# The mask product of the second attention over 128 partitions instead of one

## Chip, cores and metric

One core of a Trainium2 chip. The time is the device time of one execution in microseconds (us). Engines: TensorE (PE; its weight loads are listed as PEld), VectorE (DVE), ScalarE (ACT), GpSimd (POOL), SyncE (SP, which here only issues transfers).

## What is computed

Two layers, each an attention to a context of 77 rows and a feed-forward part, each behind a layer norm with a residual. Tokens: 2 x 512, width 128. The part that matters here is the second attention, with 4 heads of 32, whose keys are masked:

```python
x = x + _L0_xattn_ref(_layernorm(x), ctx, ctx, Wq, Wk, Wv, Wo)
x = x + _L0_ffn_ref(_layernorm(x), W1, W2, Wr)            # 8 experts, 2 of them per token
x = x + _L1_xattn_ref(_layernorm(x), ctx, mask, ...)      # below
x = x + _L1_ffn_ref(_layernorm(x), ...)                   # base product and 4 low-rank parts, 1 per token

# _L1_xattn_ref
logits = jnp.einsum('BTKGH,BSKH->BKGTS', q, k)
masked = jnp.where(mem_mask[:, None, None, None, :], logits, MASK_FILL)
probs = jax.nn.softmax(masked, axis=-1)
enc = jnp.einsum('BKGTS,BSKH->BTKGH', probs, v)
return jnp.einsum('BTNH,NHD->BTD', enc, out_w)
```

## The kernel before

The program is written by hand, one block of instructions for each engine, with semaphores between them; the order on each engine is the order in the code. The 1024 tokens are 8 tiles of 128, and from the first feed-forward part on four quarters of two tiles each.

The bulk of TensorE's work is the first feed-forward part: a loop over 64 units (`for u in range(UNITS)`, line 1280). A unit is a pair of 128-wide chunks of one expert for one quarter. `down(u)` (line 1183) issues the four down products of a unit in float32 (line 1191; the profile counts two rows for each, so eight), and `up(u + 4)` (line 1162) six up products of a later unit (lines 1176, 1177, 1180). ACT applies the SiLU (line 396), DVE multiplies by the gate and adds into `X` (`gated`, line 729). There are 16 units in a quarter; `m` counts quarters, `k` units within one. The later layers of the quarters that are already done are placed between the units by `k`: the turn of the layer norm at `k == 2`, the query projection at 4, the scores `nat1` at 7, the turn of the probabilities at 12 or 13, and so on. The last quarter's second layer has no loop to lie in and follows it as a tail, with idle products (`keep_clock`, line 1268) between its steps.

`nat1(q)` (line 1205) computes the scores of the second attention for one quarter. For each of its two tiles it adds four products into one bank of 308 columns (4 heads x 77 keys): high query by high key (line 1213), high query by low key (line 1214), low query by high key (line 1215), and the mask product (line 1217), which adds a row `fill` of 0 or -2^100 to every token: weights `onesr`, a row of 128 ones, times `fill`, both on one partition. `nat1` is called four times: for quarters 0, 1 and 2 in the loop (at `m` of 1, 2 and 3), for quarter 3 in the tail.

Behind it DVE takes the maximum and subtracts it (`subtract_max`, line 752, lines 758 and 759), tile by tile; ACT takes the exponential (`exp1`, line 411, line 413). In the loop DVE then goes on with an older quarter's routing in the second feed-forward part (`match`, `margins`, `choose_one`, which ends in line 815), for which TensorE waits in `gated_down_rows` (line 1248, product L1251) at `k == 11`.

`mask_rows` on DVE (line 622) writes `keep`, `onesr` and `fill` once, early in the loop. POOL begins with a row of memsets (lines 257 to 262), the last of them for `mcat`, then waits for the variances of the first layer norm (line 229).

Of the kernel before, what the change touches and what calls it, by code (L numbers as in the profile page):

```python
# [5 lines left out]
P = 128  # L6
B, S, D = 2, 512, 128
# [4 lines left out]
KC = 77  # L12
# [7 lines left out]
H1, HD1 = 4, 32  # L20
# [34 lines left out]
def fused_layers(nc, x, ctx_nat, ctx_t, ctx_4, mask, c0, w0, c1, w1, up_w, down_w, out):  # L55
    fp32 = mybir.dt.float32
    f32r = mybir.dt.float32r
# [7 lines left out]
    with ExitStack() as ctx:  # L65
        def sb(name, shape, dt=fp32):
            return ctx.enter_context(nc.sbuf_tensor(name, shape, dt))
# [43 lines left out]
        Kbhi = sb("Kbhi", [P, B, H1 * KC], f32r); Kblo = sb("Kblo", [P, B, H1 * KC], f32r)  # L111
        V1 = sb("V1", [KC, B, HD1])
        maskw = sb("maskw", [1, B * KCP // 4], mybir.dt.uint32); keep = sb("keep", [1, B, KC])
        fill = sb("fill", [1, B, H1 * KC], f32r); onesf = sb("onesf", [1, P]); onesr = sb("onesr", [1, P], f32r)
        mx1 = sb("mx1", [P, TILES, H1])
        Q1hi, Q1lo = Zhi, Zlo
        Qr = sb("Qr", [P, 2, SQ]); Pn1 = sb("Pn1", [P, TQ, H1 * KC]); sq = sb("sq", [P, TQ, E1, PROJ])
# [102 lines left out]
        def _(pool):  # L220
            def link(ins, count=[0]):
                count[0] += 1
                ins.then_inc(pool_step, 1)
                pool.wait_ge(pool_step, count[0])
# [34 lines left out]

            nc.gpsimd.memset(euler[:, :, :], EULER)  # L260
            link(nc.gpsimd.memset(ones1[:, :], 1.0))
            nc.gpsimd.memset(mcat[:, :, :, :].bitcast(fp32), 0.0).then_inc(consts, 1)
            pool.wait_ge(consts, 1)
            inverse_root_first(0)
# [217 lines left out]
        def _(dve):  # L482
            def link(ins, count=[0]):
                count[0] += 1
                ins.then_inc(dve_step, 1)
                dve.wait_ge(dve_step, count[0])
# [135 lines left out]
            def mask_rows():  # L622

                dve.wait_ge(ld_mask, 16)
                link(nc.vector.tensor_copy(keep[:, :, :], maskw[:, :].bitcast(u8).rearrange("p (b k) -> p b k", b=B)[:, :, 0:KC]))
                link(nc.vector.memset(onesf[:, :], 1.0))
                link(nc.vector.tensor_copy(onesr[:, :], onesf[:, :]))
                nc.vector.tensor_scalar(fill[:, :, :].rearrange("p b (i k) -> p b i k", i=H1), keep[:, :, :].unsqueeze(2).broadcast_to([1, B, H1, KC]),
                                        -1.0, -NEVER, ALU.add, ALU.mult).then_inc(fill_ok, 1)

            def context_rows():
# [198 lines left out]
            gated(1)  # L830
            z_low(1)
            mask_rows()
            gated(2)
            logits_copy(1)
# [37 lines left out]
            for m in range(2, NQ):  # L872
                p, r = m - 1, m - 2
# [564 lines left out]
```

## Time and profile before

| | |
|---|---|
| median of 3 runs | 216.76 us (216.54 to 216.82) |
| the profiled execution | 216.55 us, of which the span is 214.70 us |
| granted clock of TensorE | 1.00 over the span, its level of 2.4 GHz |
| PE busy | 202.3 us (94%) |
| DVE busy | 133.7 us (62%) |
| ACT busy | 88.4 us (41%) |
| POOL busy | 52.0 us (24%) |

The span is the time from the first to the last recorded instruction. A busy PE is not one that streams columns all the time: products are pipelined, a product's row begins before the one ahead has ended, and the distance from one start to the next says more than a row's length. The chain of work that ended last shows such distances.

### The profile page before, as it was taken

What the parts mean: (1) busy time and instruction counts of PE and PEld (TensorE: products, weight loads), DVE (VectorE), ACT (ScalarE), POOL (GpSimd) and SP (SyncE); (2) the same over time, 40 slices, a digit from 0 to 9 for tenths busy, and PEclk for the clock granted to TensorE, in tenths of its full rate; (3) what the DMA queues carried; (4) which work ended last, traced back from release to release, by engine and by line L of the source; (5) the groups of instructions that cost most, each with busy time, mean ns of one, the idle gap of its engine ahead of it and who ended that gap; (6) DMA issues with size and microseconds to landing.
All of it is one profiled execution on the core that took longest, in us unless ns stands there. A gap on an engine that the chain in (4) does not pass through costs nothing.

```text
span 214.7 us, 3857 instructions
## 1 busy us (share of the span) xinstructions
PE 202.3 (94%) x1463; PEld 165.7 (77%) x1463; DVE 133.7 (62%) x422; ACT 88.4 (41%) x149; POOL 52.0 (24%) x57
## 2 busy tenths in 40 slices
PE   7989999969999999999989999998999998999983
PEld 5736553335799999999988999887899897766762
DVE  2698768396988878635612816821563671585883
ACT  2275666574334434433383343284234237014010
POOL 2235995007942007400000111110020130101110
PEclk9999999999999999999999999999999999999999
DMA  6996033000000000000000000000000000000001
GB/s 187 383 382 252 2 95 103 0 0 3 0 3 2 0 3 3 0 3 0 3 0 0 3 0 0 3 2 0 27 0 2 3 0 0 27 0 0 2 0 49
DMA packets 4988, 8.27 MB, mean 39 GB/s; under 512 B 413, under 2 KB 3178, under 8 KB 4714
## 3 DMA queue, kind: packets, MB, share of 16 engines
q1 hardware_dynamic: 4394, 7.33, 9.7%
q10 hardware_dynamic: 576, 0.71, 1.2%
q8 instruction: 11, 0.18, 0.4%
q14 instruction: 7, 0.06, 0.1%
HBM read 7.51 MB, written 0.52 MB: 37 GB/s over the span
## 4 chain that ended last, share of the span: by engine, by line
PE 61%; DVE 6%; ACT 5%; issue 3%; POOL 1%; ACTq 0%; POOLq 0%; DVEq 0%
PE PS L1191 24%; PE PS L1176 7%; PE PS L1177 7%; PE PS L1180 7%; DVE PTs L766 2%; PE PS L1270 2%; ACT L413 2%; PE PS L1223 2%; PE PS L1231 1%; PE PS L947 1%; PE PS L1217 1%; PE PS L1202 1%; ACT Pn L413 1%; PE PS L1265 1%; PE PS L1039 1%
## 5 line engine op out<-in xcount | busy, mean ns | idle before, releaser
L396 ACT ACTIVATE H<-PS 128x512 f32<-128x512 f32 x64 | 38.0, 597 | 74.7 <-PE PS L1180 74.4
L1191 PE MATMUL PS<-W2s,H 128*128 128x128 f32 x512 | 68.4, 277 | 0.0
L1191 PEld LDWEIGHTS PS<-W2s,H 128*128 128x128 f32 x512 | 62.5, 192 | 1.7 <-ACT H L396 0.8
L1176 PE MATMUL PS<-Zhi,W1hi 128*128 128x256 f32 x128 | 41.2, 322 | 1.0 <-ACT H L396 1.0
L1180 PE MATMUL PS<-Zlo,W1hi 128*128 128x256 f32 x128 | 36.0, 282 | 0.0
L1177 PE MATMUL PS<-Zhi,W1lo 128*128 128x256 f32 x128 | 36.0, 281 | 0.0
L235 POOL TENSOR_TENSOR rstd<-ve,mhalf 128x2 f32<-128x2 f32 x12 | 8.4, 698 | 98.4 <-DVE ve L499 98.4
L737 DVE SCALAR_TENSOR_TENSOR X<-PS,gate,X 128x128 f32<-128x128 f32 x64 | 19.4, 344 | 15.6 <-PE PS L1191 15.3
L1176 PEld LDWEIGHTS PS<-Zhi,W1hi 128*128 128x128 f32 x128 | 24.4, 191 | 2.2 <-issue 2.2
L1177 PEld LDWEIGHTS PS<-Zhi,W1lo 128*128 128x128 f32 x128 | 24.4, 190 | 0.0
L1180 PEld LDWEIGHTS PS<-Zlo,W1hi 128*128 128x128 f32 x128 | 24.1, 188 | 0.0
L503 DVE TENSOR_SCALAR Z<-X,mv,rstd 128x128 f32<-128x128 f32 x32 | 11.3, 402 | 5.7 <-POOL rstd L235 4.5
L1270 PE MATMUL PS<-W1hi,identr 128*128 128x512 f32 x52 | 14.3, 409 | 0.0
L357 ACT ACTIVATE PTs<-PS 103x1024 f32<-103x1024 f32 x12 | 11.9, 1024 | 5.7 <-PE PS L1027 5.7
L954 PE MATMUL PS<-warm 128*128 128x512 f32 x29 | 11.0, 524 | 1.5 <-DVE warm L655 1.5
L1270 PEld LDWEIGHTS PS<-W1hi,identr 128*128 128x128 f32 x52 | 9.1, 188 | 2.6 <-issue 0.4
L244 POOL TENSOR_TENSOR W1lo<-Wst,W1hi 128x512 fp32r<-128x512 f32 x8 | 10.7, 1340 | 0.6
L766 DVE RECIPROCAL PTs<-PS 128x256 f32<-128x256 f32 x4 | 7.0, 1755 | 5.5 <-PE PS L1231 5.5
L330 ACT ACTIVATE Qaug<-PS 96x512 fp32r<-96x512 f32 (+1 forms) x12 | 7.1, 591 | 6.4 <-PE PS L962 4.5
L954 PEld LDWEIGHTS PS<-warm 128*128 128x128 f32 x29 | 7.0, 256 | 3.3 <-DVE warm L655 1.4
L491 DVE BATCH_NORM_STATS2 stats<-X 128x6 f32<-128x128 f32 x32 | 7.5, 281 | 3.1 <-DMA X<-x 2.9
L745 DVE TENSOR_TENSOR Qr<-PS,C1s 128x512 f32<-128x512 f32 x4 | 2.8, 692 | 10.5 <-PE PS L1202 10.5
(166 smaller groups left out, 300.6 us busy)
## 6 DMA issues: line engine op xcount, KB each, us to landing
Wst<-up SPq DMA_DIRECT2D x8, 256.0 KB, 5.9
W2s<-down SPq DMA_DIRECT2D x2, 1024.0 KB, 11.5
C1s<-c SPq DMA_DIRECT2D x1, 749.0 KB, 7.8
W1s<-w SPq DMA_DIRECT2D x1, 581.0 KB, 9.1
X<-x SPq DMA_DIRECT2D x2, 256.0 KB, 4.6
out<-X SPq DMA_DIRECT2D x4, 128.0 KB, 1.8
C0s<-c ACTq DMA_DIRECT2D x1, 356.0 KB, 6.5
ctx<-ctx SPq DMA_DIRECT2D x1, 308.0 KB, 6.7
```

Of the source, the lines that this page charges most:

```text
L244: nc.gpsimd.tensor_tensor(W1lo[:, e, :], Wst[:, k, :], W1hi[:, e, :].bitcast(fp32), ALU.subtract).then_inc(w_up, 1)
L357: nc.scalar.activation(PT[:, u, :, :], PS[0:BK, bank:bank + 2, :], ACT.Exp, scale=float(HD0) ** -0.5).then_inc(exp_ok, 1)
L396: nc.scalar.activation(H[:, u % NH, :], PS[:, u % 2, :], ACT.Silu).then_inc(silu_ok, 1)
L503: last = nc.vector.tensor_scalar(Z[:, t, :], X[:, t, :], mv[:, t, 0:1], rstd[:, t:t + 1], ALU.subtract, ALU.mult)
L737: last = nc.vector.scalar_tensor_tensor(X[:, t, :], PS[:, 2 + n % NY, k * P:(k + 1) * P], gate[:, t, e:e + 1], X[:, t, :], ALU.mult, ALU.add)
L766: link(nc.vector.reciprocal(rs1, PS[:, PV1[q], SQ:2 * SQ]))
L954: nc.tensor.matmul(PS[:, bank, :], warm[:, 0:P], warm[:, :], start=True, stop=True)
L1176: nc.tensor.matmul(to, hi, Zhi[:, columns_of(q)], start=(i == 0), stop=False)
L1177: nc.tensor.matmul(to, lo, Zhi[:, columns_of(q)], start=False, stop=False)
L1180: last = nc.tensor.matmul(to, hi, Zlo[:, columns_of(q)], start=False, stop=(i == 1))
L1191: last = nc.tensor.matmul(PS[:, 2 + n % NY, t * P:(t + 1) * P], H[:, u % NH, i * SQ + t * P:i * SQ + (t + 1) * P], W2s[:, e, 2 * pair + i, :],
L1270: nc.tensor.matmul(PS[:, bank, :], identr[:, :], W1hi[:, 0, :], start=True, stop=True)
```

## The change

`fill` and `onesr` get 128 partitions instead of one. POOL sets both to zero at the start, ahead of `mcat`. DVE writes row 0 of each as before. The mask product is written as before; since its operands now have 128 partitions, it runs over 128, of which 127 hold zeros in both operands.

```diff
-        fill = sb("fill", [1, B, H1 * KC], f32r); onesf = sb("onesf", [1, P]); onesr = sb("onesr", [1, P], f32r)
+        fill = sb("fill", [P, B, H1 * KC], f32r); onesf = sb("onesf", [1, P]); onesr = sb("onesr", [P, P], f32r)
...
             link(nc.gpsimd.memset(ones1[:, :], 1.0))
+            nc.gpsimd.memset(fill[:, :, :].bitcast(fp32), 0.0)
+            nc.gpsimd.memset(onesr[:, :].bitcast(fp32), 0.0)
             nc.gpsimd.memset(mcat[:, :, :, :].bitcast(fp32), 0.0).then_inc(consts, 1)
...
-                link(nc.vector.tensor_copy(onesr[:, :], onesf[:, :]))
-                nc.vector.tensor_scalar(fill[:, :, :].rearrange("p b (i k) -> p b i k", i=H1), keep[:, :, :].unsqueeze(2).broadcast_to([1, B, H1, KC]),
+                link(nc.vector.tensor_copy(onesr[0:1, :], onesf[:, :]))
+                nc.vector.tensor_scalar(fill[0:1, :, :].rearrange("p b (i k) -> p b i k", i=H1), keep[:, :, :].unsqueeze(2).broadcast_to([1, B, H1, KC]),
                                         -1.0, -NEVER, ALU.add, ALU.mult).then_inc(fill_ok, 1)
```

No instruction changes its place. On POOL, at the start of the program, two are added (`ones` is the tile `ones1`; L229 is the inverse root of the first layer norm):

```order
 L260 MEMSET euler 128x8
 L261 MEMSET ones 77x32
-L262 MEMSET mcat 128x1024
+L262 MEMSET fill 128x616
+L263 MEMSET onesr 128x128
+L264 MEMSET mcat 128x1024
 L229 ISA
 L229 TENSOR_TENSOR rstd<-ve,mhalf 128x4
```

The memset of `mcat` and all that POOL does after it stand two instructions later.

## Rows read from the trace of the kernel before

**Rows 1.** The page, part 1: busy us (share of the span) xinstructions.
```profile
PE 202.3 (94%) x1463; PEld 165.7 (77%) x1463; DVE 133.7 (62%) x422; ACT 88.4 (41%) x149; POOL 52.0 (24%) x57
```
**Rows 2.** Chain that ended last, second call of nat1: start us, us, what.
```profile
133.93 0.14 PE PS L1213
...
134.22 0.14 PE PS L1215
134.36 0.34 PE PS L1217
134.70 0.34 PE PS L1213
...
135.31 0.34 PE PS L1217
135.65 1.09 PE PS L1191 x8
...
137.45 0.89 PE PS L1191 x8
...
148.85 0.64 PE PS L1265 x4
149.49 1.09 PE PS L1191 x8
```
**Rows 3.** Lines 1217 and 1215, all calls: duration ns min/median/max, starts, forms.
```profile
L1217 PEld LDWEIGHTS PS<-fill,onesr x8: 181/181/181, 101.6 to 193.5; 1*128 1x128 f32 x8
L1217 PE MATMUL PS<-fill,onesr x8: 399/404/407, 101.6 to 193.5; 1*128 1x308 f32 x8
...
L1215 PE MATMUL PS<-Kbhi,Zlo x8: 297/302/304, 101.3 to 193.3; 128*128 128x308 f32 x8
```
**Rows 4.** Timeline, second call: start us, us, engine, line, operation, [idle before].
```profile
133.91 0.30 PE L1214 MATMUL PS<-Kblo,Zhi 128*128 128x308 f32 x1
133.92 0.19 PEld L1215 LDWEIGHTS PS<-Kbhi,Zlo 128*128 128x128 f32 x1
134.06 0.30 PE L1215 MATMUL PS<-Kbhi,Zlo 128*128 128x308 f32 x1
134.29 0.41 PE L1217 MATMUL PS<-fill,onesr 1*128 1x308 f32 x1
```
**Rows 5.** Timeline behind the second call, the last two behind the third.
```profile
134.73 0.48 DVE L758 TENSOR_REDUCE mx<-PS 128x4 f32<-128x308 f32 x1 [1.57 <-PE PS L1217]
...
139.71 1.28 ACT L413 ACT_TABLE_LOAD   x1
...
141.25 0.22 DVE L815 TENSOR_TENSOR dn<-dn,eq 128x64 f32<-128x64 f32 x1
...
142.11 0.38 PE L1251 MATMUL PS<-C0s,dn 128*32 128x128 f32 x2
...
143.78 0.35 PE L1176 MATMUL PS<-Zhi,W1hi 128*128 128x256 f32 x1 [0.40 <-ACT H L396]
...
176.25 0.22 DVE L815 TENSOR_TENSOR dn<-dn,eq 128x64 f32<-128x64 f32 x1
...
177.30 0.38 PE L1251 MATMUL PS<-C0s,dn 128*32 128x128 f32 x2
```
**Rows 6.** Timeline of the fourth call, in the tail.
```profile
193.00 0.48 DVE L758 TENSOR_REDUCE mx<-PS 128x4 f32<-128x308 f32 x1 [0.44 <-PE PS L1217]
...
193.51 0.40 PE L1217 MATMUL PS<-fill,onesr 1*128 1x308 f32 x1
...
193.95 0.48 DVE L758 TENSOR_REDUCE mx<-PS 128x4 f32<-128x308 f32 x1
...
195.51 0.20 PEld L947 LDWEIGHTS PS<-C0s,Z 128*128 128x128 f32 x2 [0.26 <-DVE Z L503]
```
**Rows 7.** Timeline of POOL at the start.
```profile
1.27 0.96 POOL L262 MEMSET mcat<- 128x1024 f32 x1
5.95 1.02 POOL L229 TENSOR_TENSOR rstd<-ve,mhalf 128x4 f32<-128x4 f32 x1 [3.72 <-DVE ve L499]
```

## The prediction

> **What bounds the kernel now.** I read the engine totals first, then the chain of work that ended last in order of time, then the rows around the mask product, then the DVE, ACT and POOL rows behind it. TensorE is busy for 94% of the span [rows 1], so the reader should look for places where it is busy without streaming columns. The mask product is such a place. Line 1217 is the last of four products into one bank. The chain [rows 2] shows the second call of `nat1`: products of lines 1213 to 1215, each over 128 partitions, take 0.14 us each. The mask product over one partition takes 0.34, and the 128-partition product behind it takes 0.34 again instead of 0.14. This happens in both tiles of the call. After the second tile the next eight down products (L1191) take 1.09 us where eight such products behind 128-partition work take 0.89. The same 1.09 stands behind line 1265, whose products run over 32 partitions. So the loss goes with a change in the number of partitions, once on entering and once on leaving, and not with the mask itself.
>
> The forms [rows 3] say the same of a single product: 404 ns for 1x308 against 302 for 128x308, at the same column count. In the timeline [rows 4] L1215 starts 0.15 us after L1214, but L1217 starts 0.23 us after L1215.
>
> **The change, part by part.**
>
> *The eight mask products.* There are four calls of `nat1` with two tiles each. After the change line 1217 has the form of lines 1214 and 1215 (128x128 weights, 308 columns, same type), so I cost it with their rows. In the loop, from the first product to the end of the eight down products behind the call, before: 135.65 - 133.93 = 1.72, plus 1.09, makes 2.81 us. After: the first two products of the call step by 134.22 - 133.93 = 0.29, so 0.145 each; eight of them make 1.16, plus 0.89, makes 2.05. That is 0.76 us per call. Three calls lie in the loop of 64 units, where TensorE works without a break around them: 3 x 0.76 = 2.28 us.
>
> As for what could eat it: DVE's maximum waits for the first tile (it idles 1.57 us until L1217 [rows 5]), so DVE starts earlier by the first tile's gain alone. That is 0.09 (0.23 less 0.14) plus 0.10 (404 less 302 ns), so 0.19 us. TensorE moves ahead by 0.76 and DVE by 0.19. The next place where TensorE needs DVE is the turn of the gated rows, L1251, four units later. In the second call DVE's last step for it ends at 141.25 + 0.22 = 141.47, and L1251 starts at 142.11 [rows 5]. Moved, these are 141.28 and 141.35, still in the right order by 0.07. In the third call 176.47 becomes 176.28, and 177.30 becomes 176.54, a margin of 0.26. The first call has no L1251 behind it. A wait of some hundredths in the second call costs nothing, because TensorE waits 0.40 us for ACT soon after anyway (L1176 at 143.78 [rows 5]). That ACT wait comes from a table load begun at 139.71. It follows TensorE's own up product of two units after `nat1`, so it moves ahead with TensorE and eats nothing.
>
> *The fourth call* lies in the tail, where nothing but the last quarter is left. There DVE waits 0.44 us for the first tile [rows 6]. The second tile ends at 193.51 + 0.40 = 193.91, and DVE takes it up at 193.95 only because its two steps on the first tile end there. With the change the second tile is ready 0.6 us early and waits for DVE. TensorE's spare time goes into idling before the turns of the next layer norm, which wait for DVE already (0.26 idle before L947 [rows 6]). So the tail gains 0.19 and not 0.76. The bounds are 0 (DVE was late anyway) and 0.76 (all of it). I take 0.19, since DVE's idle row ends with L1217.
>
> *The two memsets on POOL.* They are put ahead of the one of `mcat`, which takes 0.96 us for 1024 elements [rows 7]. In proportion 616 and 128 take 0.58 and 0.12, 0.70 together; the upper bound is two of 0.96, so 1.9. They are hidden: POOL then idles 3.72 us until DVE's variances [rows 7], and this idle time is the cover. Without it the first layer norm would be late by 0.7.
>
> *The three DVE writes* of `keep`, row 0 of `onesr` and row 0 of `fill` keep their sizes and cost nothing more. Weight loads keep their 128 columns (0.18 us for one partition [rows 3], 0.19 for 128 [rows 4]), and where they can run ahead of the product they are covered.
>
> *Sum:* 2.28 + 0.19 = 2.47 us. The profiled execution took 216.55 us (span 214.70), the median of the runs is 216.76. So 214.08 from the profiled execution and 214.3 from the median, which lies 0.2 above it; I say **214.1**.
>
> **A rule weighed.** The rows put the loss at 0.38 us per mask product (0.76 for two): 404 against 302 ns in the product itself [rows 3], and the rest in the steps before and behind it [rows 2]. The Trainium skill, TensorE: Matmul & The Clock Gate, in the table of "Why this matters for your kernels", says that a single product with K of 32 takes the same time as one with K of 128, and wins only where several run side by side. By that rule the wide product would be as long as the narrow one and the time would stay 216.55; the trace does not agree here, and the case is rival 1.
>
> **The rivals.**
>
> 1. *No change, 216.55.* The number of partitions sets no pace, and the change does not do what it is about. The gap would then belong to the end of an accumulation with a semaphore (L1217 is the last of its group and the only one that signals), and such a product would stay. For: line 1217 differs in that too. Against: line 1265's 32 partitions show the same 1.09, and the gap opens before L1217, not only behind it. Chance 5%.
>
> 2. *DVE becomes the bound behind the loop's calls.* If its way to L1251 is longer than the rows show, TensorE waits there. It gains 0.76 - 0.19 = 0.57 on DVE in calls two and three, so up to 1.1 us come back: 216.55 - 2.47 + 1.1 = 215.2. It decides from the point where DVE's L815 ends after TensorE reaches L1251. The margins are 0.07 and 0.26, and the 0.40 wait behind covers the first. Chance 6%.
>
> 3. *The tail gains in full*, 4 x 0.76 = 3.04 us: 213.5. It needs TensorE, not DVE, to hold the last quarter up; [rows 6] speak against it. Chance 6%.
>
> 4. *Slower: the weight load of the wide mask product does not run ahead.* Load and product would then follow one another, 0.19 + 0.30 = 0.49 us, for the mask product and for the one behind it. That is 0.98 against 0.68 now (0.34 twice [rows 2]): 0.30 us more for each of six in the loop and one in the tail, 2.1 us, 218.7. It decides by whether the load begins before the product ahead ends. Against it: the load of L1215 begins at 133.92, while L1214 runs from 133.91 for 0.30 us [rows 4], both over all 128 partitions. Chance 2%. The Trainium skill, TensorE: Matmul & The Clock Gate, section "The mechanism", states a rule of this kind: weight loads overlap running products only when the row groups differ; by that rule the wide form would lose. The trace does not agree with it in this row.
>
> **How the numbers follow.** The forecast has 81%, the rivals 5, 6, 6 and 2. The likeliest time is 214.1. The unknowns inside it are the tail (0 to 0.76), the rounding of the chain's steps (0.14 or 0.145, 0.1 us over the loop) and the 0.2 us between the profiled execution and the median; most of them lie in 213.7 to 214.5. The range has to hold 8 in 10; I stretch it to 213.4, which takes in the full tail, and to 214.8, which takes in half of what rival 2 gives back, counted from the median. 0.2% is 0.43 us, about what a measurement of this kernel can tell from no change. Faster by more: forecast, rivals 2 and 3, 93%. Same: rival 1, 5%. Slower: 2%.
>
> **What would show it.** Line 1217 in the profile after: 302 ns for 128x308 instead of 404, no idle time before its load, a step of 0.14 in the chain, and 0.89 for the eight products of L1191 behind it. The end of the loop should come 2.3 us earlier. TensorE idling before L1251 would show rival 2; the second tile waiting for DVE in the tail would confirm the 0.19. If line 1217 still shows a step of 0.34, the reason given here is wrong. If the steps are as said but the time is over 214.8, TensorE was not the bound.

## The result, and the profile after

| | before | after |
|---|---|---|
| median, runs beside one another | 216.65 us (6 runs) | 214.44 us (6 runs) |
| ratio, 95% interval | | 0.9907, 0.9885 to 0.9929 |
| profiled execution | 216.55 us, span 214.70 | 214.23 us, span 211.70 |

The changed kernel is faster by about 2 us, and 214.44 lies in the range of the prediction, 0.3 above its number. Two more sets of runs on other occasions, told below, gave ratios of 0.9886 and 0.9900.

Behind the two added lines all line numbers of the changed kernel are larger by two: the mask product is line 1219, the products ahead of it 1215 to 1217, the down products 1193. Its two forms, as the view of one line gives them, answer to [rows 3]:

```profile
L1219 PEld LDWEIGHTS PS<-fill,onesr x8: 187/188/189, 100.9 to 190.1; 128*128 128x128 f32 x8
L1219 PE MATMUL PS<-fill,onesr x8: 298/302/304, 101.1 to 190.3; 128*128 128x308 f32 x8
```

The product takes 302 ns where it took 404, and the load, now 188 ns, has no idle time ahead of it any more. The second call in the chain that ended last (start us, us, what) answers to [rows 2]:

```profile
132.75 0.14 PE PS L1215
...
133.17 0.14 PE PS L1219
133.31 0.14 PE PS L1215
...
133.73 0.14 PE PS L1219
133.88 0.89 PE PS L1193 x8
```

Every step is 0.14, entering and leaving the mask product alike, and the eight down products behind the call take 0.89 instead of 1.09. From the first product to the end of the down products it is 133.88 - 132.75 + 0.89 = 2.02 us, where it was 2.81.

The timeline shows what the lost time is. Among products of one width a weight load (PEld) runs beside the product ahead of it [rows 4]. In the kernel before, the load of the mask product and the load of the product behind it do not: each has 0.15 to 0.18 us of idle time ahead of it, and begins only when the product ahead is nearly done (L1215 runs from 134.06 for 0.30 us, L1217 from 134.29 for 0.41). After the change the load of the mask product begins at the same time as the product ahead of it. Before and then after, second call (line 1217 of the changed kernel is the last wide product, not the mask product):

```profile
134.29 0.18 PEld L1217 LDWEIGHTS PS<-fill,onesr 1*128 1x128 f32 x1 [0.18 <-issue]
...
134.62 0.19 PEld L1213 LDWEIGHTS PS<-Kbhi,Zhi 128*128 128x128 f32 x1 [0.15 <-issue]
```

```profile
132.87 0.30 PE L1217 MATMUL PS<-Kbhi,Zlo 128*128 128x308 f32 x1
132.87 0.19 PEld L1219 LDWEIGHTS PS<-fill,onesr 128*128 128x128 f32 x1
```

A load of 0.18 to 0.19 us that is not hidden is about what a step loses (0.34 less 0.14). What holds the load up the trace does not name.

To compare whole executions I use the first products of the four calls and the last step of DVE in that chain, which leave the varying start of the program out. Here are the first and the last of them, before and then after:

```profile
101.21 0.14 PE PS L1213
...
211.99 0.42 DVE X L528
```

```profile
100.82 0.14 PE PS L1215
...
208.99 0.42 DVE X L530
```

That is 110.78 us before and 108.17 after: 2.61 us less. The other 0.39 us by which the changed kernel's span is shorter (3.00 in all) were there before the first call, where the mask product has not run yet. This start varies by itself: over fourteen traces of nine kernels the first call began between 100.73 and 101.79 us. The fourteen idle products at its beginning took 6.08 us in the trace of before and 5.62 in this one.

The same stretches for all kernels of this study, each from its own trace (us; the kernels are told below):

| kernel | call 1 to 2 | 2 to 3 | 3 to 4 | 4 to end | sum |
|---|---|---|---|---|---|
| before | 32.72 | 35.20 | 23.08 | 19.78 | 110.78 |
| before as control | 32.73 | 35.20 | 23.08 | 19.79 | 110.80 |
| after (first of three; the others within 0.02) | 31.93 | 34.40 | 22.30 | 19.54 | 108.17 |
| paired | 32.34 | 34.82 | 22.67 | 19.74 | 109.57 |
| 1 partition of the wide buffers | 32.73 | 35.20 | 23.09 | 19.78 | 110.80 |
| 32 partitions | 32.71 | 35.21 | 23.08 | 19.80 | 110.80 |
| 64 partitions | 32.73 | 35.20 | 23.08 | 19.79 | 110.80 |
| 65 partitions | 31.94 | 34.42 | 22.30 | 19.55 | 108.21 |
| wide in the tail alone | 32.73 | 35.20 | 23.08 | 19.53 | 110.54 |
| last product wide too | 31.94 | 34.05 | 21.91 | 19.59 | 107.49 |

Traces of one kernel agree here within 0.02 us, so these columns tell differences that the times, which scatter by half a microsecond and more, cannot.

### The profile page after: what moved, and what is told of

Read it like the earlier page. It is cut to its first block, busy times and chain, and to the rows that moved or that the text cites. A ratio compares the mean times of both kernels' runs of the same rounds, so it can differ in the third digit from the quotient of the medians.

```text
span 211.7 us, 3859 instructions
## 1 busy us (share of the span) xinstructions
PE 198.8 (94%) x1463; PEld 164.7 (78%) x1463; DVE 133.2 (63%) x422; ACT 88.3 (42%) x149; POOL 52.8 (25%) x59
## 4 chain that ended last, share of the span: by engine, by line
PE 60%; DVE 7%; ACT 5%; issue 3%; POOL 1%; ACTq 0%; POOLq 0%; DVEq 0%
PE PS L1193 24%; PE PS L1178 7%; PE PS L1179 7%; PE PS L1182 7%; DVE PTs L768 2%; ACT L415 2%; PE PS L1233 1%; PE PS L949 1%; PE PS L1225 1%; PE PS L1204 1%; PE PS L1272 1%; ACT Pn L415 1%; DVE Z L505 1%; PE PS L1267 1%; PE PS L1041 1%
## 5 line engine op out<-in xcount | busy, mean ns | idle before, releaser
L956 PE MATMUL PS<-warm 128*128 128x512 f32 x29 | 10.5, 506 | 1.5 <-DVE warm L657 1.5
L332 ACT ACTIVATE ZT<-PS 128x256 f32<-128x256 f32 (+1 forms) x14 | 5.8, 413 | 8.4 <-PE PS L949 7.9
```

Of the source, the lines that this page charges most:

```text
L332: return nc.scalar.activation(to, source, ACT.Copy)
```

## The experiments

**Is the narrow product slow, or the change of width?** In the kernel before, the second tile's mask product is put first, so that the two narrow products of a call stand side by side.

```diff
                 for t in range(TQ):
...
+                    if t:
+                        nc.tensor.matmul(to, onesr[:, :], fill[:, b, :], start=True, stop=False)
-                    nc.tensor.matmul(to, Q1hi[:, at], Kbhi[:, b, :], start=True, stop=False)
+                    nc.tensor.matmul(to, Q1hi[:, at], Kbhi[:, b, :], start=(t == 0), stop=False)
...
-                    nc.tensor.matmul(to, Q1lo[:, at], Kbhi[:, b, :], start=False, stop=False)
-                    nc.tensor.matmul(to, onesr[:, :], fill[:, b, :], start=False, stop=True).then_inc(nat1_ps, 1)
+                    last = nc.tensor.matmul(to, Q1lo[:, at], Kbhi[:, b, :], start=False, stop=(t == 1))
+                    if t == 0:
+                        last = nc.tensor.matmul(to, onesr[:, :], fill[:, b, :], start=False, stop=True)
+                    last.then_inc(nat1_ps, 1)
```

> The kernel before, with the mask product over one partition as before, but in the second tile of each call it comes first, so that the two narrow products stand side by side. Theory (each change of the number of partitions costs about 0.19 us): two changes per call instead of four, so half of the gain of the change, 0.4 us in each of three calls in the loop and nothing in the tail (the first tile ends as before): 1.2 us faster, 0.9945. Rival (a narrow product is slow by itself, whatever stands beside it): no change, and line 1217 steps by 0.34 twice as before.

Measured: 216.06 us, 0.9975 of before (0.9961 to 0.9988). In the table, 0.38, 0.38 and 0.41 us less in the three calls of the loop and 0.04 in the tail, 1.21 in all. The second call in the chain (line 1215 is now the first of the three wide products and 1217 the last, 1219 the first tile's mask product, 1214 the second tile's, 1191 the down products):

```profile
133.67 0.14 PE PS L1217
133.81 0.34 PE PS L1219
134.15 0.14 PE PS L1214
134.29 0.34 PE PS L1215
...
134.92 0.89 PE PS L1191 x8
```

A narrow product behind a narrow one steps by 0.14. The 0.34 stands only where the width changes: into the first, and out of the second. The down products, which now follow a wide product, are back at 0.89 although nothing was widened. The rival, a narrow product that is slow by itself, falls. So does the first rival of the prediction: the semaphore and the end of the group still sit on the narrow product of the first tile, and what follows it costs 0.14.

The timeline agrees with the reading of the loads: that of the second narrow product runs beside the first one, and that of the wide product behind the two waits again.

```profile
133.74 0.41 PE L1219 MATMUL PS<-fill,onesr 1*128 1x308 f32 x1
133.85 0.18 PEld L1214 LDWEIGHTS PS<-fill,onesr 1*128 1x128 f32 x1
...
134.22 0.19 PEld L1215 LDWEIGHTS PS<-Kbhi,Zhi 128*128 128x128 f32 x1 [0.19 <-issue]
134.22 0.41 PE L1215 MATMUL PS<-Kbhi,Zhi 128*128 128x308 f32 x1
```

So 0.41 us is not the length of a narrow product: the wide product behind a narrow one has it too, and the narrow one behind a narrow one takes 298 ns (median of line 1214), like a wide one.

Of the 1.2 us the times show only half, 0.6: their median span is 213.5 where that of before is 214.8, but the time outside the span has grown. That is taken up below.

**From which width on?** The changed kernel with `onesr[0:R, :]` and `fill[0:R, b, :]` in line 1219, R of 1, 32, 64 and 65. The rows left out hold zeros, so the sums are the same.

> The changed kernel with its buffers and memsets of 128 partitions, but the product takes one partition of them. Theory: the memsets are hidden and the width of the product is all, so the time of before, 216.5, within 0.3; line 1219 steps by 0.34. Rival (the buffers or their memsets bring a part): faster than before, or slower by up to 0.7.

> The product over 32 partitions of the zeroed buffers. Theory: one partition and 32 are one mode, so the steps of one partition stay: 0.34 and 0.34 around it, 1.09 for the eight down products behind. Rival (the cost falls with the number of idle rows): steps between 0.34 and 0.14.

> The product over 64 partitions. Theory (the loss is a change between modes of 32, 64 and 128 rows): steps of 0.34 and 0.34 around the product as with one partition. Rival (any product over more than a quarter of the rows is as good as a full one): 0.14.

> The product over 65 partitions. Theory (modes of 32, 64 and 128 rows): the first width that is handled as 128, so steps of 0.14 and 0.89 for the eight down products behind it, as in the changed kernel. Rival (only equal widths go without loss): 0.34 and 1.09 still.

Measured: R = 1 took 216.87 us, 1.0006 of before (0.9988 to 1.0023); R = 32 and 64 took 216.68 and 216.69 and R = 65 213.68, from one run each. The chains around the first tile's mask product, for 32, 64 and 65 in this order (for 65 the second tile's, with the down products):

```profile
134.33 0.14 PE PS L1217
134.47 0.34 PE PS L1219
134.81 0.34 PE PS L1215
...
135.76 1.09 PE PS L1193 x8
```

```profile
134.46 0.14 PE PS L1217
134.60 0.34 PE PS L1219
134.94 0.34 PE PS L1215
...
135.90 1.09 PE PS L1193 x8
```

```profile
133.69 0.14 PE PS L1217
133.83 0.14 PE PS L1219
133.98 0.89 PE PS L1193 x8
```

Among the widths tried it is a step, not a slope: 1, 32 and 64 partitions cost the same, 65 cost nothing. So padding to 65 gains as much as padding to 128. R = 1 also says that the wider buffers bring and cost nothing from the first call on: its four stretches are those of before. The memsets lie ahead of these stretches. For them there are the time of R = 1, whose interval leaves room for some tenths of a microsecond, and POOL's idle time, shown further below.

The Trainium skill, TensorEngine Tiling (Array Packing), lists row modes of 32, 64 and 128 (section Available Configurations) and says that a change of mode drains the engine (section Key Properties). The page does not say which mode a product of 65 rows takes. If a product takes the smallest mode that holds its rows, 64 rows are another mode than 128 and 65 are not; the traces agree with that, and give the price that the page does not, two changes for 0.39 us. No run sets 32 rows beside 64.

Not every 1.09 has this cause. The same 1.09 stands behind line 1231 of the kernel before, whose products run over 77 partitions and write 32 each, to four places:

```profile
151.29 1.00 PE PS L1231 x16
152.29 1.09 PE PS L1191 x8
```

It is there after the change too (behind line 1233). The runs above found 65 and 128 partitions alike, and 77 lies between; no run here changes these products, so what causes the 1.09 behind them is open.

To see whether the two widths are alike in time as well:

> The product over 65 partitions, timed. Theory: the same as the changed kernel within 0.3 us, since its trace from the first call to the end took 108.2 us as well (before 110.8).

Measured: 214.34 us, 0.9899 (0.9880 to 0.9917); the changed kernel on the same chip 214.43.

**Who holds the tail up?** The changed kernel, wide in the fourth call alone: `k = P if q == 3 else 1`, and the product over `onesr[0:k, :]` and `fill[0:k, b, :]`.

> The changed kernel with the wide product in the fourth call alone, the one in the tail; the three in the loop take one partition. Theory: DVE waits for the first tile only, so from the first product of the call to the end 0.2 us less than before, and the time 216.3 or 0.999. Rival (TensorE holds the tail up): 0.76 less, 0.9965.

Measured: 217.13 us, 1.0023 of before (1.0006 to 1.0040), and in the trace 0.25 us less from the fourth call to the end. The trace bears the theory out: 0.25 and not 0.76. The changed kernel's tail shows why (timeline; compare [rows 6]):

```profile
190.04 0.48 DVE L760 TENSOR_REDUCE mx<-PS 128x4 f32<-128x308 f32 x1 [0.26 <-PE PS L1219]
...
190.26 0.30 PE L1219 MATMUL PS<-fill,onesr 128*128 128x308 f32 x1
...
190.95 0.47 DVE L760 TENSOR_REDUCE mx<-PS 128x4 f32<-128x308 f32 x1
...
192.50 0.20 PEld L949 LDWEIGHTS PS<-C0s,Z 128*128 128x128 f32 x2 [0.48 <-DVE Z L505]
```

The call's first product in the chain, before and then after:

```profile
192.21 0.14 PE PS L1213
```

```profile
189.45 0.14 PE PS L1215
```

DVE takes the first tile 190.04 - 189.45 = 0.59 us after the call's first product, where it was 193.00 - 192.21 = 0.79: 0.20 us gained. The second tile ends at 190.56 and lies until DVE comes to it at 190.95. What TensorE gained beyond that it spends waiting: its idle time before the load of the next turns is 0.48 us, where it was 0.26 [rows 6].

But the time of this kernel is not lower than that of before, it is higher by 0.4 to 0.5 us, which neither theory says. The spans tell where: their median over the ten runs is 214.9, as before (the start, which varies by a microsecond, hides a quarter of one). What grew is the part of the time outside the span, 2.44 us against 1.82.

**The time outside the span.** To see whether that part comes with the way of measuring, I ran the kernel before in the place of a changed one, and the changed kernel beside it.

> The kernel before itself in the place of a changed kernel, as a control. The earlier runs of the changed kernel lay 1.9 to 2.9 us above their spans, those of before 1.7 to 2.2. If this belongs to the way of measuring, this run lies as far above its spans as they, and its ratio is up to 1.002; if it belongs to the kernels, it stays at 1.8 and the ratio at 1.000.

> The changed kernel once more, beside before on one chip, to narrow the ratio. If the three steps read from the traces are the whole story (0.79 us in each of three calls in the loop, 0.2 in the tail), it is 2.6 us faster, a ratio of 0.988. If something outside the traced chain takes a part back, the ratio stays at 0.991 or above.

> The changed kernel a third time beside the control. If the way of measuring adds 0.2 to 0.8 us, the ratio to the control's times is 0.988 (2.6 us); if the kernel itself does, 0.990.

Measured: the control 216.58 us, 0.9999 (0.9982 to 1.0016). The changed kernel 214.46 us, 0.9886 (0.9858 to 0.9914), and 214.43 us, 0.9900 (0.9880 to 0.9921); the first lies between what the two readings asked for, the second is 0.990 of the control's time too, as the reading by the kernel has it. Time less span, medians of the runs (number of runs):

| kernel | time less span, us |
|---|---|
| before, three sets | 1.85 (23), 1.82 (15), 1.92 (17) |
| before as control | 1.92 (12) |
| 1 partition of the wide buffers | 1.82 (10) |
| after, three sets | 2.44 (6), 2.07 (6), 2.52 (4) |
| 65 partitions | 2.26 (4) |
| paired | 2.59 (12) |
| wide in the tail alone | 2.44 (10) |
| last product wide too | 1.94 (5), 1.97 (4) |

The control lies with before, so the way of measuring does not do it. The medians of the kernels differ, by up to 0.7 us, though one kernel varies nearly as much from run to run: the changed one lay from 1.90 to 2.88 us above its spans, the kernel before from 1.74 to 2.24. This takes back a part of what the spans gain: the median span of the changed kernel's three sets is 212.0 to 212.3, 2.5 to 2.9 less than the 214.8 to 214.9 of before; its time is less by 2.0 to 2.5 (the ratios). Two kernels that differ in the width of two products alone (one partition of the wide buffers, and wide in the tail) differ in it by 0.6.

The DMA view of a trace reaches a little past the span. In eleven of the fourteen traces it holds one packet of the queue for instructions (q8) behind the last instruction. Here are the first 1.6 us behind it, before and then after, as the view by windows gives them (the last number is GB/s of DMA):

```profile
214.66:216.26 1.60, 0.00 (x0) 0.00 (x0) 0.00 (x0) 0.00 (x0) 0.00 (x0) 0.70 0.04 10
```

```profile
211.66:213.26 1.60, 0.00 (x0) 0.00 (x0) 0.00 (x0) 0.00 (x0) 0.00 (x0) 0.50 0.00 0
```

In the trace of before the packet has come by then, in that of after it has not: it starts 1.0 us behind the last instruction in the one and 1.7 us in the other. The two go together in all eleven: where it starts 0.9 to 1.2 us behind, that execution's time lies 1.85 to 2.22 us above its span; where it starts 1.7 to 2.0 us behind, 2.43 to 2.71. Both kinds occur for the changed kernel (1.7, 1.0 and 2.0 in its three traces). That this packet is what the time waits for is not shown, and why it comes late in some executions stays open.

**A version that is faster than both.** The prediction read the same 1.09 behind line 1265, whose product runs over 32 partitions (line 1267 after the change). Here the gated rows `dn` are kept in 128 columns, 96 of them zeroed at the start; their turn then gives 128 rows, ACT copies all of them, and the product runs over 128 partitions. The weights' further rows are zero as the host packs them. DVE's steps on `dn` keep their 32 columns (`dn[:, ts, 0:RSUM]`; not printed).

```diff
-        OnT1, rs1, gdT = flat[:, 4 * SQ:5 * SQ], flat[:, 5 * SQ:6 * SQ], flat[0:RSUM, 6 * SQ:7 * SQ]
...
-        pj = sb("pj", [P, TILES, PROJ]); dn = sb("dn", [P, TILES, RSUM])
+        OnT1, rs1, gdT = flat[:, 4 * SQ:5 * SQ], flat[:, 5 * SQ:6 * SQ], flat[:, 6 * SQ:7 * SQ]
...
+        pj = sb("pj", [P, TILES, PROJ]); dn = sb("dn", [P, TILES, P])
...
+            nc.gpsimd.memset(dn[:, :, :], 0.0)
...
-                copy(gdT, PS[0:RSUM, GD[q], 0:SQ]).then_inc(gdt_ok, 1)
+                copy(gdT, PS[:, GD[q], 0:SQ]).then_inc(gdt_ok, 1)
...
-                    last = nc.tensor.transpose(PS[0:RSUM, GD[q], t * P:(t + 1) * P], dn[:, q * TQ + t, :], ident)
+                    last = nc.tensor.transpose(PS[:, GD[q], t * P:(t + 1) * P], dn[:, q * TQ + t, :], ident)
...
-                    last = nc.tensor.matmul(PS[:, LAST[q], t * P:(t + 1) * P], gdT[:, t * P:(t + 1) * P], W1s[0:RSUM, W1["up"]], start=False, stop=(t == TQ - 1))
+                    last = nc.tensor.matmul(PS[:, LAST[q], t * P:(t + 1) * P], gdT[:, t * P:(t + 1) * P], W1s[:, W1["up"]], start=False, stop=(t == TQ - 1))
```

> The changed kernel, and the same for the last product of the second feed-forward part (line 1267 there, 32 partitions): the gated rows are kept in 128 columns, 96 of them zero, so that their turn gives 128 rows and the product runs over 128 partitions. Theory: about 0.2 us on entering and 0.2 on leaving in each of two calls in the loop, 0.8 us, and 0.1 to 0.3 in the tail: about 1 us faster than the changed kernel, 0.984 of before. Rival (this product's gap has another cause, its wait for ACT): no faster than the changed kernel, 0.988 to 0.991.

> The changed kernel with the last product over 128 partitions too, a second time on one chip with the changed kernel: 0.6 to 0.9 us faster than it, 0.984 to 0.986 of before.

Measured: 213.33 us, 0.9852 (0.9827 to 0.9877), and 213.47 us, 0.9855 (0.9838 to 0.9872), the second beside the changed kernel's 214.43. The chain of the changed kernel and of this one at the product (lines 1267 and 1268; 1193 and 1194 are the down products):

```profile
146.16 0.71 PE PS L1259 x4
146.87 0.64 PE PS L1267 x4
147.51 1.09 PE PS L1193 x8
```

```profile
146.11 0.71 PE PS L1260 x4
146.82 0.45 PE PS L1268 x4
147.27 0.89 PE PS L1194 x8
```

0.64 became 0.45 and 1.09 became 0.89: 0.39 a call, 0.35 and 0.39 in the table's two stretches with such a call in the loop. The tail gained nothing, against the 0.1 to 0.3 that I expected: its stretch is 0.05 us longer. There the product waits for ACT's copy, which waits for the turn, and the turn of 128 columns takes 0.44 us instead of 0.39. TensorE stands idle for 0.46 us before the product in the changed kernel's tail, so nothing is ahead of it beside which a load could run, and its four rows take 0.71 us at either width. In the table this version is 0.68 us faster than the changed kernel. Its time is lower by 0.96, a little more than the 0.6 to 0.9 expected of the second set: its median span is shorter by 0.45, and the time outside the span by 0.55, 1.97 us against 2.52.

## Why the prediction was right

*What bounds the kernel.* Right. TensorE is busy for 94% of the span as before, and what was taken from its path in the loop came out at the end in full.

*The price of the mask product.* Right in kind, a little low: 0.79, 0.80 and 0.78 us a call instead of 0.76. That the number of partitions sets it was read from one line more, 1265; the 1.09 behind line 1231 (77 partitions) stands in the same chain, a little further on, and was not weighed. The runs with 32, 64 and 65 partitions settle the mask product all the same. The term was built of eight steps of 0.145, from the first two products of a call; the other steps are 0.14, and eight took 133.88 - 132.75 = 1.13 us instead of 1.16.

*What could eat it (rival 2).* It did not decide, by the margin that was read. The turn of the gated rows after the change, in the second call, answers to [rows 5]:

```profile
137.73 1.28 ACT L415 ACT_TABLE_LOAD   x1
...
139.81 0.23 DVE L817 TENSOR_TENSOR dn<-dn,eq 128x64 f32<-128x64 f32 x1
...
140.13 0.39 PE L1253 MATMUL PS<-C0s,dn 128*32 128x128 f32 x2
...
141.79 0.35 PE L1178 MATMUL PS<-Zhi,W1hi 128*128 128x256 f32 x1 [0.39 <-ACT H L398]
```

DVE ends at 140.04 and TensorE starts at 140.13, 0.09 apart where 0.64 lay between them before; 0.07 had been worked out. In the third call it is 0.28 for 0.26. By these rows one more gain of this size at the same place would be lost in part. TensorE's wait for ACT behind it is 0.39 as it was 0.40, and the table load came forward with TensorE.

*The tail (rival 3).* 0.24 instead of 0.19, of which 0.20 is DVE's earlier start; the trace of the kernel that is wide in the tail alone shows 0.25. The second tile waits for DVE, as was said.

*The memsets.* Hidden as said. On POOL, compare [rows 7]:

```profile
1.27 0.62 POOL L262 MEMSET fill<- 128x616 f32 x1
...
1.96 0.96 POOL L264 MEMSET mcat<- 128x1024 f32 x1
...
6.04 1.02 POOL L229 TENSOR_TENSOR rstd<-ve,mhalf 128x4 f32<-128x4 f32 x1 [3.12 <-DVE ve L501]
```

`mcat` begins 0.69 us later (0.70 was estimated), and POOL still idles 3.12 us until DVE.

*The weight load (rival 4).* It runs ahead: line 1219's load begins at 132.87, as the product ahead begins, and the steps are 0.14. A load that does not run ahead is what the loss looked like in the kernel before, at products of unlike width. The prediction set the loss down to a longer product, 404 against 302 ns, and to the steps around it, and did not read the idle time before the loads; its sum, taken from whole steps, does not depend on that.

*The rule on narrow products.* The Trainium skill, TensorE: Matmul & The Clock Gate, has a single product over 32 rows take the time of one over 128 (table of "Why this matters for your kernels"). That holds in this kernel for a narrow product behind a narrow one, a step of 0.14 and 298 ns, and not where the width changes.

*The number.* 2.47 us were forecast, the traces show 2.61, the medians 2.2 to 2.3. The missing term is the time outside the span, which I took to be the same for both kernels: 216.55 - 214.70 = 1.85 us before, 2.1 to 2.5 after. Without it the forecast would have been 0.14 us too high; with it, it is 0.3 us too low. That the two errors have opposite signs is luck, though each alone would have left the time in the range.

## What to carry to other kernels

In this kernel, among products over 128 partitions at the clock's upper level, a lone product over 1, 32 or 64 costs some 0.4 us of TensorE beside its columns, 0.2 into it and 0.2 out of it, where TensorE works without a break. Padded with zero rows to 65 or 128 it costs nothing. For the 32-partition product of line 1267, padded to 128, the price was the same. Other widths and the lower clock were not tried. Pad such a product with zero rows, or put such products side by side, and look in the chain for a step that is too long both at the product and at the one behind it, and in the timeline for idle time before both loads. What it is worth is read from who waits: the whole of it in the loop that TensorE bounds, the first tile's share in a tail where DVE waits for the first tile.

## What was not expected

That 64 partitions cost as much as one, and 65 nothing: 1.09 and 0.89 us for the eight down products behind. That a wide product behind a narrow one is as long as the narrow one itself, 0.41 us. And that kernels whose spans are equal within 0.1 us (214.9 for the one that is wide in the tail alone and for before) can differ by 0.6 us in the time outside them.
